# A last output chunk in four transfers, and one semaphore each for the q and k scratch

**Profiler page.** One profiled execution on the slowest core, in us unless ns is written; L12 is line 12 of the kernel. 1 busy time (PEld: TensorE's weight loads), 2 busy tenths in 40 slices (PEclk: granted clock), 3 DMA queues, 4 the chain that ended last, 5 costly groups with the idle time before them and its releaser, 6 DMA issues.

```text
span 605.1 us, 17855 instructions
## 1 busy us (share of the span) xinstructions
PE 567.5 (94%) x6596; PEld 497.1 (82%) x6596; DVE 458.6 (76%) x928; ACT 345.2 (57%) x610; POOL 229.8 (38%) x446
## 2 busy tenths in 40 slices
PE   1899999999689999999999999999878999999997
PEld 1789999999668888888888888888665788899996
DVE  5977777778687988879878798877572777777764
ACT  1765455556236666866667666576556655554542
POOL 6373333333646353542545435434131033333310
PEclk9999999999889999999999999999999999999999
DMA  6630000000867666655575555766500011111111
GB/s 204 213 111 6 0 0 0 0 0 4 242 181 207 184 188 187 166 149 174 165 200 166 149 165 159 206 165 168 153 2 3 1 36 35 35 35 35 35 35 36
DMA packets 71142, 63.45 MB, mean 105 GB/s; under 512 B 4130, under 2 KB 64322, under 8 KB 71106
## 3 DMA queue, kind: packets, MB, share of 16 engines
q1 hardware_dynamic: 69922, 62.81, 35.9%
q10 hardware_dynamic: 1184, 0.14, 0.2%
HBM read 33.03 MB, written 29.36 MB: 103 GB/s over the span
## 4 chain that ended last, share of the span: by engine, by line
PE 82%; DVE 9%; DMA 3%; ACT 2%; POOL 2%; issue 1%; SPq 1%; DVEq 0%; POOLq 0%
PE bank L173 18%; PE bank L534 17%; PE bank L1062 13%; PE bank L670 7%; PE bank L1057 6%; PE bank L1118 5%; PE bank L1193 4%; PE bank L1158 3%; PE bank L156 2%; PE bank L1121 2%; PE bank L1131 2%; DVE mx L860 2%; DVE g_lo L257 1%; DMA w1f<-w1t 1%; PE bank L1181 1%
## 5 line engine op out<-in xcount | busy, mean ns | idle before, releaser
L860 DVE TENSOR_REDUCE mx<-bank 128x2 f32<-128x512 f32 (+1 forms) x192 | 118.4, 681 | 32.8 <-PE bank L1062 32.7
L534 PE MATMUL bank<-w2q,g_hi 128*128 128x256 f32 x512 | 124.4, 284 | 1.8 <-DVE g_lo L257 1.5
L240 ACT ACTIVATE g<-bank,b1c 128x512 f32<-128x512 f32 x128 | 88.1, 691 | 64.7 <-PE bank L173 61.5
L534 PE MATMUL bank<-w2q,g_lo 128*128 128x256 f32 x512 | 122.5, 280 | 0.0
L982 ACT ACTIVATE probs<-bank 128x512 f32<-128x512 f32 x192 | 111.1, 597 | 11.7 <-PE bank L1062 4.1
L534 PEld LDWEIGHTS bank<-w2q,g_hi 128*128 128x128 f32 x512 | 96.4, 188 | 3.6 <-DVE w2q L372 1.3
L534 PEld LDWEIGHTS bank<-w2q,g_lo 128*128 128x128 f32 x512 | 96.4, 188 | 0.6
L312 POOL TENSOR_TENSOR res<-res,b2h 128x1024 f32 (+1 forms) x16 | 38.4, 2400 | 133.2 <-DVE xn L147 128.6
L257 DVE TENSOR_TENSOR g_lo<-g,g_hi 128x512 fp32r<-128x512 f32 x128 | 82.6, 686 | 3.1
L173 PE MATMUL bank<-xt_hi,w1q 128*128 128x512 f32 x240 | 76.9, 402 | 2.0 <-DVE xt_lo L167 2.0
L173 PE MATMUL bank<-xt_lo,w1q 128*128 128x512 f32 x240 | 76.1, 398 | 0.0
(11 more groups left out here) (129 smaller groups left out, 1172.6 us busy)
## 6 DMA issues: line engine op xcount, KB each, us to landing
qk_slots<-parts SPq DMA_DIRECT2D x32, 384.0 KB, 3.7
q<-qk_slots SPq DMA_DIRECT2D x32, 384.0 KB, 4.0
k<-qk_slots SPq DMA_DIRECT2D x32, 384.0 KB, 4.8
qk_slots<-parts SPq DMA_DIRECT2D x32, 256.0 KB, 3.4
res<-x SPq DMA_DIRECT2D x8, 512.0 KB, 3.6
qk_slots<-parts SPq DMA_DIRECT2D x32, 128.0 KB, 3.2
out<-res SPq DMA_DIRECT2D x8, 512.0 KB, 2.9
w1f<-w1t SPq DMA_DIRECT2D x2, 512.0 KB, 6.4
```

The source lines that it names most:

```text
L240: nc.scalar.activation(g[:, f, :], of[:], ACT.Gelu, bias=b1c[:, f:f + 1]).then_inc(g_ready, 1)
L534: last = nc.tensor.matmul(to[:, 0:D], part[:, f, t * P:(t + 1) * P], w2q[:, f, :], start=f == 0 and part is g_hi, stop=f == FC - 1 and par ...
L860: nc.vector.tensor_reduce(o, i, AX.X, ALU.max).then_inc(s_done, 1)
```

**Old kernel.**

| | us |
|---|---|
| median of 3 runs | 605.15 (605.0 to 605.78) |
| profiled execution, its own time | 606.82 |
| its span | 605.1 |
| TensorE busy | 567.5 (94%) |
| VectorE busy | 458.6 (76%) |
| ScalarE busy | 345.2 (57%) |
| chain that ended last, by engine | PE 82%, DVE 9%, DMA 3%, ACT 2%, POOL 2%, issue 1%, SPq 1% |

**Task.**

```python
def ffn(x):                       # weights rounded to -1, 0, 1
    h = jnp.einsum('bsd,fd->bsf', x, w1q) + b1
    return jnp.einsum('bsf,df->bsd', gelu(h), w2q) + b2

def attn(x):                      # 16 heads of 16
    q, k, v = (heads(x @ W.T) for W in (Wq, Wk, Wv))
    q, k = rope(q), rope(k)
    s = jnp.einsum('bhqd,bhkd->bhqk', q, k) / 4
    p = softmax(jnp.where(causal, s, -jnp.inf))
    return merge(jnp.einsum('bhqk,bhkd->bhqd', p, v)) @ Wo.T

x = x + 0.5 * ffn(layernorm(x))
x = x + attn(layernorm(x))
x = x + 0.5 * ffn(layernorm(x))   # x is (16, 256, 256), float32
```

**Modification.** The last chunk of the output leaves as four transfers, each after its own token tile. The stores of a batch count on one semaphore for q and another for k: q's load waits for q's three stores, k's load for k's three, and ScalarE waits for each before it writes that tile's `parts` again.

```diff
-                          [sem(f"qkv_stored{p}") for p in range(2)])
+                          [[sem(f"qkv_{t}_stored{p}") for t in "qk"] for p in range(2)])
...
-                        with sp.Fori(0, CHUNKS) as c:
+                        with sp.Fori(0, LAST) as c:
                             sp.wait_ge(y_done, CT * (base + c) + CT + 2)
                             sp.dma_start(out[bass.ts(c, CN), :].rearrange("(t p) d -> p t d", p=P), res[:, bass.ts(c, CT), :])\
                               .then_inc(out_s, 16)
-                        sp.wait_ge(out_s, 16 * CHUNKS)
+                        for t in range(CT * LAST, CT * CHUNKS):
+                            sp.wait_ge(y_done, CT * base + t + 1 + 2)
+                            sp.dma_start(out[t * P:(t + 1) * P, :], res[:, t, :]).then_inc(out_s, 16)
+                        sp.wait_ge(out_s, 16 * (LAST + CT))
...
-STORES = 16 * (len(Q_RUNS) + len(K_RUNS))
+STORES = 16 * len(Q_RUNS)
...
-          .then_inc(turning.stored[par], 16)
+          .then_inc(turning.stored[par][t], 16)
...
-                if h == 0:
-                    sp.wait_ge(stored[par], STORES * (p.turn(2) + 1))
                 heads = slice(HALF * h, HALF * h + HALF)
                 for buf, qk in ((q6, 0), (k6, 1)):
+                    if h == 0:
+                        sp.wait_ge(stored[par][qk], STORES * (p.turn(2) + 1))
                     sp.dma_start(buf[par][FENCE:SCORED, heads, :].rearrange("r h s -> r (h s)"),
...
-                if t == 0 and p.has(1):
-                    act.wait_ge(stored[par], STORES * p.turn(3))
+                if p.has(1):
+                    act.wait_ge(stored[par][t], STORES * p.turn(3))
```

**Estimate beforehand.** The prediction took attention to be bound by TensorE nearly everywhere, with gains only at its opening and in the last transfer. 605.15 less 1.4 (opening) and 1.0 (tail) gave 602.75, say 602.7 us, range 601.2 to 604.2.

**Outcome.** About level: a run takes 0.49% less time than it did.

| | before | after |
|---|---|---|
| median, us | 605.56 (5 runs, 605.0 to 606.53) | 602.77 (5 runs, 602.54 to 603.21) |
| ratio | | 0.9951, 95% interval 0.9937 to 0.9965 |
| profiled execution, its span | 605.1 | 600.8 |
| TensorE / VectorE busy, us | 567.5 / 458.6 | 567.2 / 458.9 |

The kernel is 2.79 us faster by the medians. The profiled execution of before took 606.82 us, 1.3 us more than that kernel's median, so the 4.3 us between the two spans overstate the change.

A forecast was written before the change was run, and what follows sets the result against it.

The forecast's parts named there:

- splitting the semaphore buys nothing in the steady part: Attention once running: TensorE bounds it, q and k loads come periods ahead of their products, so the split gains nothing there.
- the opening gives 1.4 us: Attention's opening, batch 0 through DRAM scratch: k lands about 1.4 us earlier, and this should reach the end.
- k's load would no longer share the DMA engines with q's 384 KB: Opening: q's load starts near 155.5, not 157.5; not sharing saves k's load 1.3 us at 300 GB/s, 1.0 taken.
- the forecast's own 3.9 us: Opening: assumed time from issue to landing of q's last store, issued at 151.13, like the store on the chain.
- q's earlier load might hold up k's last stores: Opening, strongest opposing case: stores slow by as much as is saved, tail hardly sooner, 605.1 us; within 0.2% had chance 0.13.
- the tail gives 1.0 us: Kernel's end: last transfer of 128 KB, not 512 KB, moves in 0.4 us, not 1.5; 1.1 us go, 1.0 taken.
- The 0.1 us taken off for the issues of four transfers: Kernel's end: 1.0 us taken of the 1.1 us gain, for small costs of four issues.
- the clock might add up to 2 us: Opening: with 1.8 us idle TensorE's clock may stay high, not 0.50, giving up to 2 us more; none counted.
- The sum: Whole kernel: 605.15 - 1.4 - 1.0 = 602.75, say 602.7 us, range 601.2 to 604.2; faster by over 0.2% had chance 0.84.

**Why the prediction was right, and where its steps missed.**

**Main cause.** The gain is the sum of two waits on transfers at places where TensorE has nothing else to do. In the traces, splitting the semaphore brings the first score product 1.4 us nearer to the first store (13.25 to 11.83 us, four traces each), and the four transfers bring the end 1.5 us nearer to the last add (3.67 to 2.20 us). That is 2.9 us, of which 0.3 goes back late in attention; the medians gave 2.79, and 2.49 when the kernel was run again. Alone, the semaphores took 1.25 us off the median (ratio 0.9987, interval 0.9974 to 0.9999) and the transfers 1.40 (0.9979, interval 0.9966 to 0.9992).

**That splitting the semaphore buys nothing in the steady part: right, and it costs a little once.** From the first product to the last add all eight traces have 436.2 to 437.5 us, and the mean is 436.9 with one semaphore and 436.8 with two. Between two outputs near the end of attention the stretch is 0.29 us longer with the semaphores split (18.08 to 18.10 in place of 17.80 where the clock held, 18.73 in place of 18.44 where it fell), which the forecast did not have and no run explains.

**That the opening gives 1.4 us, as 0.4 from an earlier issue of k's load and 1.0 from a quicker landing: right in the sum, off in both parts.** Counted from the first store, the issue came 0.63 us earlier: q's issue was no longer ahead of it, and k's stores landed 0.2 us sooner, which the forecast did not have. k landed 4.55 us after its issue in place of 5.42, 0.87 us less. That is 1.50 in this pair of traces; the mean of four and four has 0.62 and 0.81, 1.42 in all. The four traces with one semaphore have 5.08 to 5.49 us to landing, the four with two have 4.41 to 4.74. That two misses of 0.2 us cancel is luck.

**That k's load would no longer share the DMA engines with q's 384 KB, since q's could start when its own stores had landed, near 155.5: this step failed in part.** q's last store landed 3.3 us after its issue, at 153.9, and q's load began at 154.23, right behind the sixth store's issue: SyncE's queue held it, not the stores. (By the forecast's own 3.9 us, 151.13 gives 155.1 and not 155.5.) Yet q's load took 5.3 us and landed at about 159.5, 2.7 us after k's was issued, so the two still shared. What changed is that the transfers had a hole from 157.0 to 158.5 us, 0 GB/s, where 180 GB/s moved afterwards. How much of k's quicker landing is owed to that, no run separates.

**That q's earlier load might hold up k's last stores, so that the opening gives nothing: it did not happen.** The last store landed 3.71 to 3.76 us after its issue in the four traces with q's load under way, and 3.91 to 3.93 in the four without.

**That the tail gives 1.0 us: the mechanism was right, the term too small.** It measured 1.47 us. The landing of the last transfer went from 2.9 to 1.7 us, 1.2 against the 1.1 worked out from the rate. The 0.1 us taken off for the issues of four transfers was of the wrong sign: the last issue stands outside the loop and begins 0.03 us after the add in place of 0.28. A kernel with the one transfer of 512 KB kept, but written behind the loop, has the same 0.03, and its span ends 0.3 us sooner after the add; its median, 605.63 us, does not show it. The Trainium skill, page "DMA: Bandwidth & Descriptors", section "Anatomy of one DMA — SWDGE (gpsimd) path", splits a transfer issued by GpSimd into a fixed part of about 2.0 us and one that scales with the bytes. The last transfers here, issued by SyncE, agree in kind, a quarter of the bytes still taking 1.7 us of 2.9; but 1.7 us in all is already less than that fixed part, and for this path the measurement decides.

**That the clock might add up to 2 us, none of it counted: right to leave out, and wrong in what decides it.** The low clock does cost 1.85 us at the opening when it lasts as long as in the trace of before, about 6.8 us: with the idle time filled by products, the work from the first product to VectorE's next statistics took 10.94 us in place of 12.79. But a shorter idle time did not keep the clock up: after 1.81 us it stayed at 1.00 in the first trace of the changed kernel, and after 1.70 and 1.76 us it fell to 0.50 for about 3.4 us in two other traces with the split semaphores, which cost 0.98 and 0.65. Nor did a longer one make the fall longer: with the single static transfer it was 3.4 us again after 3.40 us of idle time, and cost 0.49. The Trainium skill, page "TensorE: Matmul & The Clock Gate", section "What's actually happening", says that the number of slow products at a kernel's start varies from run to run of one kernel; these traces show the like for the opening of a stage.

All three traces that were spared at the opening had a fall later, near 440 us (0.59, 0.71) or at 178 us (0.50). Each cost 0.64 us at 440 and 1.46 at 178. A fall avoided does not have to come later, though: with 13 products in the idle time six of twelve runs had a mean clock of 1.000. What that kernel gained, 0.80 us, is nearer to the cost of a short fall than to 1.85, and most runs of the kernel before (20 of 35, at 0.997) had no more low clock than such a fall.

**The sum.** 602.7 us was forecast, which is 605.15 less 1.4 and 1.0 us; the medians are 602.77 and, when it was run again beside a 605.75 of the kernel before, 603.26. That the first agrees to 0.1 us is partly luck: the kernel before had a median of 605.56 in the comparison, 0.4 above the forecast's start, the tail gave 0.5 more than its term, and 0.3 went back late in attention.

**What to carry to other kernels.**

Here the split of one semaphore into two paid only where the wait ended a chain with nothing beside it: the first trip through the scratch gave 1.4 us, and the later periods of attention gave nothing. So look for the first trip through a buffer. Let the last transfer carry only what the last instruction made: 128 KB in place of 512 KB ended 1.5 us sooner, with some 0.3 of it from an issue that no longer stood in a loop. Before a difference between two traces is read as the change's, compare the stretches ahead of the first changed instruction and the profiled execution with its kernel's median: here 0.5 us of 4.3 lay ahead of it, and the clock and a wait late in attention moved another 0.8.

**What was not expected of the hardware.**

The mean granted clock of the kernel before took values from 0.990 to 0.997 in 35 runs on one chip, and the time went with it: the twenty runs at 0.997 have a median of 605.24 us, the two at 0.990 took 607.52 and 607.68. Products with no use, put into the idle time, gave 1.000 in six of twelve runs and cut the spread from 3.4 us to 1.4, though over 12 runs in place of 35; but those six were hardly faster than the other six (604.74 against 604.81).

k's last store landed 0.2 us sooner in each of the four traces in which a load of q had been issued behind it (3.71 to 3.76 us after its issue, in place of 3.91 to 3.93). These are also the four with two semaphores, each counting three stores in place of six; no run tells which of the two it was.
